# Attention and expert layer: row maxima 28 units ahead of the scores in place of 32, with the first shift stored before the second stacks are loaded

**Profile.** How to read it: one execution, slowest core, us unless ns; L and a number is a source line. 1 busy time by engine, 2 the same in 40 slices (tenths; PEclk the granted TensorE clock), 3 DMA queues, 4 the chain that set the end, 5 groups by cost and what they waited for, 6 DMA issues and landing times. The chain is left out here.

```text
span 996.9 us, 19647 instructions
## 1 busy us (share of the span) xinstructions
PE 875.0 (88%) x5265; PEld 300.6 (30%) x5266; DVE 773.6 (78%) x1134; ACT 636.1 (64%) x1213; POOL 153.3 (15%) x274
## 2 busy tenths in 40 slices
PE   4634799999999999999999999999998777727996
PEld 2310121212222222222212222222221366617996
DVE  6928799999999999999999999999990176653654
ACT  2230388888888888888888888888888411103443
POOL 4551000000000000000000000000000033332554
PEclk9775599999999999999999999999999767657998
DMA  4455141332414224142341423414233354226773
GB/s 116 173 161 185 51 121 48 105 88 77 130 50 111 85 77 122 51 118 75 86 116 49 127 70 92 110 48 134 62 89 123 113 174 139 77 85 205 220 211 88
DMA packets 61142, 108.65 MB, mean 109 GB/s; under 512 B 20027, under 2 KB 35774, under 8 KB 54993
## 3 DMA queue, kind: packets, MB, share of 16 engines
q1 hardware_dynamic: 51952, 90.88, 32.1%
q10 hardware_dynamic: 6336, 11.01, 3.7%
q0 software_dynamic: 2816, 6.32, 1.8%
HBM read 82.86 MB, written 25.84 MB: 109 GB/s over the span
## 5 line engine op out<-in xcount | busy, mean ns | idle before, releaser
L540 DVE TENSOR_REDUCE neg_max<-m_ps 128x1 f32<-128x1024 f32 x512 | 601.7, 1219 | 60.4 <-PE m_ps L602 59.0
L576 ACT ACTIVATE probs<-s_ps 128x512 f32<-128x512 f32 x1024 | 553.9, 598 | 138.1 <-PE s_ps L621 133.0
L621 PE MATMUL s_ps<-exp_q,exp_k 75*128 75x512 bf16 x1024 | 311.7, 386 | 3.6 <-ACT probs L576 3.6
L632 PE MATMUL o_ps<-probs,v_sb 128*9 128x512 f32 x2048 | 268.6, 596 | 0.9 <-ACT probs L576 0.7
L602 PE MATMUL m_ps<-max_k,max_q 56*128 56x512 bf16 x1024 | 171.4, 399 | 29.8 <-DVE neg_max L540 16.4
L621 PEld LDWEIGHTS s_ps<-exp_q,exp_k 75*128 75x128 bf16 x1024 | 60.3, 97 | 291.5 <-ACT probs L576 289.3
L515 POOL TENSOR_TENSOR neg_pieces<-neg_t,zero_row 128x32 bf16<-128x32 f32 x32 | 8.0, 251 | 632.9 <-DVE neg_t L546 632.9
L602 PEld LDWEIGHTS m_ps<-max_k,max_q 56*128 56x128 bf16 x1024 | 48.8, 93 | 180.6 <-issue 114.5
L632 PEld LDWEIGHTS o_ps<-probs,v_sb 128*9 128x9 f32 x2048 | 30.5, 88 | 106.4 <-ACT probs L576 89.7
L1165 DVE TENSOR_TENSOR pre<-h_ps,b_sb 128x512 f32<-128x512 f32 x40 | 27.7, 692 | 40.1 <-PE h_ps L1227 34.6
L1245 PE MATMUL y_ps<-w_sb,hid 128*128 x320 | 45.4, 285 | 2.0 <-ACT hid L1210 1.0
(11 more groups left out here) (115 smaller groups left out, 439.7 us busy)
## 6 DMA issues: line engine op xcount, KB each, us to landing
max_q<-q_parts SPq DMA_DIRECT2D x68, 192.0 KB
max_k<-k_parts SPq DMA_DIRECT2D x68, 192.0 KB
up<-w ACTq DMA_DIRECT2D x40, 256.0 KB, 3.1
exp_q<-q_parts SPq DMA_DIRECT2D x48, 192.0 KB
exp_k<-k_parts SPq DMA_DIRECT2D x48, 192.0 KB
ctx_raw<-ctx_sb SPq DMA_DIRECT2D x32, 256.0 KB, 3.2
raw<-ctx_raw SPq DMA_DIRECT2D x8, 1024.0 KB, 5.9
row_in<-sorted_rows SPq DMA_DIRECT2D x40, 128.5 KB, 2.9
```

The lines of the kernel that those rows point to most:

```text
L540: nc.vector.tensor_reduce(neg_max[:, hf, col:col + 1], m_ps[u % 2][:], mybir.AxisListType.XY, ALU.max, negate=True).then_inc(m_free, 1)
L576: nc.scalar.activation(probs[t % 2][:, j, :], s_ps[s_bank(par, n)][:], ACT.Exp, scale=QK_SCALE).then_inc(exp_done, 1)
L621: nc.tensor.matmul(s_ps[s_bank(par, n)][:], exp_k[par][0:SCORE_ROWS, j, kc * P:(kc + 1) * P], exp_q[par][0:SCORE_ROWS, j, hf * HALF:(hf + ...
L632: last = nc.tensor.matmul(o_ps[j * QUAD:j * QUAD + VW, :], v_sb[par][:, kc, j, :], probs[t % 2][:, j, :], start=(kc == 0), stop=(kc == TIL ...
```

**Old kernel.**

| what | before |
|---|---|
| time, median of 3 | 999.35 us |
| the profiled execution's own time | 998.75 us, span 996.9 us |
| PE busy | 875.0 us (88%) |
| DVE busy | 773.6 us (78%) |
| ACT busy | 636.1 us (64%) |
| maxima on DVE, L540 | x512, 1219 ns each |
| exponentials on ACT, L576 | x1024, 598 ns each |
| first score tile of attention | 113.70 us |
| a step with two units of maxima | 2.61 us |
| a step of the last group, without | 2.38 us |
| granted clock of TensorE, 76 to 115 us | 0.50 |
| granted clock of TensorE, 200 to 240 us | 1.00 |

**Reference program.**

```python
# x: (4, 1024, 128); 16 heads of width 8
def attention(x, Wq, Wk, Wv, Wo):
    q, k, v = heads(x @ Wq.T), heads(x @ Wk.T), heads(x @ Wv.T)
    q, k = rope(q), rope(k)
    scores = jnp.einsum('bhqd,bhkd->bhqk', q, k) / math.sqrt(8)
    attn = jax.nn.softmax(scores, axis=-1)
    return merge(jnp.einsum('bhqk,bhkd->bhqd', attn, v)) @ Wo.T
x = x + attention(layernorm(x), Wq, Wk, Wv, Wo)
x = x + ffn(layernorm(x))   # argmax picks one of 8 experts, 128 -> 512 -> 128, gelu
```

**Modification.** PE now does 28 units of maxima before the first scores, and step t does units 2t + 28 and 2t + 29, so that the last four units of a group fall into its own first two steps. The wait for the stacks of the next group moves from step 0 to step 2. The last group's first two steps now have maxima too. Before the loop, SyncE stores and loads the first shift ahead of the loads of the second stacks, not behind them. The rest of SyncE's program is as it was.

```diff
+MAX_LEAD = 28
...
+            store_shift(sp, 0, 0, 0)
             load_max_stacks(sp, q_parts, k_parts, 1, max_q[1], max_k[1], max_in[1])
-            store_shift(sp, 0, 0, 0)
...
-                        if k == 1 and not last:
-                            if t == 0:
-                                pe.wait_ge(max_in[1 - par], (i + 2 + par) * (MAX_LOAD // 2))
-                            for u in range(2):
-                                max_pair(i + 1, 1 - par, hf, 2 * (t % TILES) + u)
+                        if k == 1:
+                            for u in range(2 * t + MAX_LEAD, 2 * t + MAX_LEAD + 2):
+                                if u == 2 * M_HALF and not last:
+                                    pe.wait_ge(max_in[1 - par], (i + 2 + par) * (MAX_LOAD // 2))
+                                if u < 2 * M_HALF:
+                                    max_pair(i, par, u // M_HALF, u % M_HALF)
+                                elif not last:
+                                    max_pair(i + 1, 1 - par, u // M_HALF - 2, u % M_HALF)
...
-            for u in range(2 * M_HALF):
+            for u in range(MAX_LEAD):
                 max_pair(0, 0, u // M_HALF, u % M_HALF, prev=u >= M_HALF)
```

**Estimate beforehand.** It took 240 attention steps of 2.61 us, a round trip between PE and ACT, as most of the time. Sum: 999.4 - 4.5 (opening) + 0.5 (last group) + 27 (waits) = 1022 us, range 1001 to 1033.

**After the run.** The kernel now needs 5.1% more time.

The changed kernel takes 1053.96 us (median of four, 1046.61 to 1055.62) where the kernel before takes 999.9: a ratio of 1.0512, interval 1.0484 to 1.0541. It is 5% slower. The profiled execution has a span of 1051.6 us. In what follows, a run that is over 1.5% above the fastest of its kernel at a lower mean clock is left out, which is one run, of 1078.95 us.

The account below looks back on a forecast made before the run.

Parts of the forecast that it names:

- the late shift: Attention, each of 15 groups: the next group's first shift lands at 367.9, PE asks at 365.9 and stands still some 2 us.
- the term for the waits: PE's waits for the first shift in attention: 1.8 us a group, 15 x 1.8 = 27 us added.
- Scores begin 4.5 us sooner: Opening before the first scores: four units of maxima fewer, 4 x 1.13 = 4.5 us saved.
- The 0.5 us for the last group: Last group's first two steps: they now do the four units, a step without maxima taking 2.38 us, so 0.5 us comes back.
- SyncE's loads follow the maxima and start two steps later, the second shift stays in time, the next group's first shift gets stuck behind the loads: SyncE in each group: everything after a maximum comes 5.2 us later; second shift in time, first shift lands at 367.9, late.
- The stores queue behind the loads: SyncE in each group: the first shift's stores queue behind the loads, its own load issued only 8.2 us after them.
- 1.8 us a group, 27 us in all: PE waiting for the first shift in attention: some 2 us, taken as 1.8 for a little slack, in each of 15 groups.
- The 8.2 us from store to load: SyncE, next group's first shift: time from its stores to the issue of its load at 360.76, about 366.0 after the change.
- little slack in PE: PE in attention: slack for which the wait of some 2 us a group was put at 1.8 us.
- a round trip between PE and ACT: Attention step: 2.61 us, 240 such steps making most of the time, with slack on DVE.
- A wait costs its own length and nothing more: PE's waits in attention: the sum counts only 1.8 us of standing still in each of 15 groups, 27 us.

**Why the prediction was wrong: the wait was forecast, the clock was not.**

The forecast was 1022 us with a range of 1001 to 1033; 1053.96 was measured. The direction and the late shift held. The sum had no term for TensorE's clock, and this term was worth 24 to 25 us; the term for the waits was some 5 us too small.

- *Scores begin 4.5 us sooner.* Held: the first score tile moved from 113.70 to 109.3 us, 4.4 us. With the late shift taken away (the next exp stacks and values loaded first, lead of 28) the kernel took 997.53 us, 3.0 us below the kernel before in the same session, and 4.2 below the one with the lead at 32 and only the order before the loop changed (1001.76 us). So the opening is worth 3 to 4 us. The 0.5 us for the last group is too small to show.
- *SyncE's loads follow the maxima and start two steps later, the second shift stays in time, the next group's first shift gets stuck behind the loads.* Held. The shift's load is issued 39.2 us into the group, forecast 37.9, and PE asks for the shift at 38.2, forecast 37.8. With seven of the nineteen loads issued earlier, and everything else as changed, no wait for a shift was left. With a lead of 30, one step more, only 0.2 us of waiting was left and the time was 1000.42 us: a threshold.
- *The stores queue behind the loads.* True of the time, and only in part of the place. Issued by POOL on a queue of its own, the stores took 7.5 us (median) up to the load that follows them when the loads were moving, and 4.3 us when they weren't; on SyncE's queue it was 8.6 and 3.1, and the kernel with POOL's queue took 1058.64 us. So of the 5.5 us that the loads add, 3.2 stay on a queue apart. The DMA engines, which both queues share, are the likely reason. The Trainium skill, "DMA: Bandwidth & Descriptors", section "Queues, rings and completion order", says that a DMA engine takes turns between the queues that have work for it, by packets. The trace agrees that both move: 35 packets of POOL's queue beside 51 of SyncE's in 2 us. Taking turns did not bring the stores in early, as 34 more of their packets still moved in the last 2 us of the loads.
- *1.8 us a group, 27 us in all.* Too small. PE stood still in all 15 groups, 1.4 to 2.9 us, 32 us in all. With eight spare matmuls in the wait, so that little but the wait was left, the kernel took 1029.26 us, 31.7 us above the kernel without waits (29.7 by the ratios, as the two ran in different sessions), or 2.0 to 2.1 us in each of 15 groups. Two readings made the term small. The 8.2 us from store to load came from one group; over the kernel before it is 8.2 to 9.1 us where the loads are moving, and after the change the median is 8.6. And the "little slack in PE" isn't there: the step was called a round trip between PE and ACT, but in the kernel before PE waits for ACT only 3.6 us before all its score tiles, and from 340 to 360 us PE is busy all the time (busy us of PE, PEld, DVE, ACT and POOL, then granted clock):

```profile
340.00:360.00 20.00, 20.00 (x127) 4.18 (x126) 18.11 (x17) 17.20 (x33) 0.99 (x4) 1.00 0.53 146
```

- *A wait costs its own length and nothing more.* The prediction doesn't say this, but its sum is built so, and this is the step that failed. At the waits TensorE's granted clock fell from 1.00 to 0.50, 2.4 to 1.2 GHz, in 8 of the 15 groups, for 3.4 to 10.2 us each, and PE was busy 899.3 us in place of 875.0 for the same matmuls. The Trainium skill, "TensorE: Matmul & The Clock Gate", section "HAM oscillation — how this bites in real kernels", describes a matmul kernel in which each wait for a transfer brings the clock down again. The trace agrees that such waits do it, though here in 8 of 15. The eight spare matmuls, which fill the wait and make nothing arrive sooner, kept the clock at 1.00 and brought 24.7 us back.

The main cause of the 54 us is thus one late transfer in each group: about 2.1 us of standing still, 32 us in 15 groups, and 24 to 25 us of half clock after it, less 4 us at most for the shorter opening. That gives 999.9 - 4 + 32 + 24.5 = 1052, against 1053.96 measured.

The range was too narrow for its own argument. A sum of 15 waits on a TensorE that had run at full clock without a pause should have had a term for the clock, or a range that reaches over one.

**What to carry to other kernels.**

When a producer is moved later, follow what is tied to it: here the maxima had room, but twelve large loads waited for the same maxima and seven more stood behind them, and the small shift needed soon afterwards met them all. Loads that don't depend on the late result go first; that one reordering turned 1053.96 us into 997.53. Ask of a wait of TensorE what it costs as time and what as clock: here 32 us and 24 us. Where it can't be avoided, spare matmuls that fit inside it can keep the clock: twelve that overran it took 1040.09 us, eight that nearly fitted 1029.26.

**What was not expected of the hardware.**

The length of a wait did not decide whether the clock fell. Windows of 1 us of the changed kernel, from two groups:

```profile
338.40:339.40 1.00, 0.00 (x0) 0.00 (x0) 0.00 (x0) 0.00 (x0) 0.00 (x0) 1.00 0.00 0
339.40:340.40 1.00, 0.00 (x0) 0.00 (x0) 0.00 (x0) 0.00 (x0) 0.00 (x0) 1.00 0.04 12
...
342.40:343.40 1.00, 1.00 (x12) 0.15 (x4) 1.00 (x2) 0.57 (x2) 0.00 (x0) 1.00 0.00 0
```

```profile
472.80:473.80 1.00, 0.38 (x5) 0.09 (x1) 0.69 (x1) 0.58 (x1) 0.00 (x0) 1.00 0.02 7
473.80:474.80 1.00, 0.21 (x1) 0.10 (x1) 0.00 (x0) 0.02 (x1) 0.00 (x0) 1.00 0.02 5
...
476.80:477.80 1.00, 1.00 (x8) 0.00 (x0) 0.90 (x1) 0.27 (x1) 0.00 (x0) 0.50 0.00 0
```

In the first group PE stood still for 2.8 us (337.7 to 340.5) and kept the full clock; in the second it stood still for 1.4 us (473.2 to 474.6) and lost it 1.0 us later. The stretches at half clock also differed in length, 3.4 to 10.2 us, which fits the spread of the changed kernel's times (1046.61 to 1055.62, against 998.83 to 1001.69 before). What decides it in a given group stays open.

Small stores were slowed by large loads of another queue: the three stores of POOL took 7.5 us (median) up to the load behind them beside SyncE's loads, and 4.3 us without, although packets of both queues moved in the same 2 us.
